# Two lower parts of expert weights on GpSimd during slot placement

## The edit

The lower parts of experts 5 and 6 are computed on GpSimd, at the head of its program in this block, each as soon as ScalarE has that expert's upper part. VectorE computes only that of expert 7, at the same place as before. TensorE waits for both semaphores. (`DVE_EARLY` was not used.)

```diff
-DVE_EARLY = (0, 1, 2)
+POOL_LATE = (EARLY, EARLY + 1)
...
                 @block.gpsimd
                 def _(pool):
+                    for e in POOL_LATE:
+                        pool.wait_ge(ewhi_s, e - EARLY + 1)
+                        pool.tensor_tensor(ew_lo[:, e], ew_raw[:, e], ew_hi[:, e].bitcast(F32), ALU.subtract).then_inc(ewlo_p_s, 1)
                     pool.wait_ge(xn2_out, 16 * NC)
                     pool.wait_ge(ids_done, 1)
...
-                    for e in range(EARLY, E):
+                    for e in range(EARLY + len(POOL_LATE), E):
                         cut_lo(e)
...
                     pe.wait_ge(ewlo_a_s, EARLY)
-                    pe.wait_ge(ewlo_s, E - EARLY)
+                    pe.wait_ge(ewlo_p_s, len(POOL_LATE))
+                    pe.wait_ge(ewlo_s, E - EARLY - len(POOL_LATE))
                     slot_tiles(pe, body)
```

## The program it belongs to

```python
scores = jnp.maximum((x @ gate_W + gate_b) / TEMP, EPS)      # 8 experts
p = jax.nn.softmax(scores, axis=-1)
_, topk_idx = jax.lax.top_k(p, 2)
w = jnp.maximum(p, W_THRES)                                  # then normed over the chosen two
comb = jnp.where(topk_mask, w / total, 0)
y = jnp.einsum('bsd,edf->bsef', x, expert_W) + expert_b      # expert_W: 8 x 512 x 512
out = jnp.einsum('bsef,bse->bsf', y, comb) / 2
```

## The kernel as it stood

| what | value |
|---|---|
| median of three runs | 765.74 us (765.25 to 766.13) |
| profiled execution, its own time | 765.98 us |
| span of the profiled execution | 764.2 us |
| PE busy | 677.5 us (89%) |
| DVE busy | 591.4 us (77%) |
| ACT busy | 461.1 us (60%) |
| POOL busy | 217.9 us (29%) |

### Its profile

One profiled execution on the slowest core, in us unless ns is written; L12 is line 12 of the kernel. 1 busy time (PEld: TensorE's weight loads), 2 busy tenths in 40 slices (PEclk: granted clock), 3 DMA queues, 4 the chain that ended last, 5 costly groups with the idle time before them and its releaser, 6 DMA issues. The chain is left out here.

```text
span 764.2 us, 14783 instructions
## 1 busy us (share of the span) xinstructions
PE 677.5 (89%) x5681; PEld 592.6 (78%) x5682; DVE 591.4 (77%) x959; ACT 461.1 (60%) x758; POOL 217.9 (29%) x197
## 2 busy tenths in 40 slices
PE   2999957999999999999999999799974599999940
PEld 2667726999999999999999999577751388888830
DVE  5568896988889999999989998778878944444466
ACT  4654879988888898889889993545544011111100
POOL 1700000222123123223321332133331356666520
PEclk9899987999999999999999999799996599999985
DMA  8121003101101110111020004951014234445599
GB/s 304 69 83 55 1 0 98 57 30 56 57 30 57 56 57 30 57 57 38 20 67 1 2 2 166 343 213 54 20 49 159 69 124 161 165 161 162 161 377 351
DMA packets 37019, 76.75 MB, mean 100 GB/s; under 512 B 4128, under 2 KB 5408, under 8 KB 36960
## 3 DMA queue, kind: packets, MB, share of 16 engines
q1 hardware_dynamic: 30720, 55.47, 20.8%
q0 software_dynamic: 6240, 20.45, 8.2%
HBM read 57.30 MB, written 18.61 MB: 99 GB/s over the span
## 5 line engine op out<-in xcount | busy, mean ns | idle before, releaser
L829 ACT ACTIVATE sg<-p_s,d_bias 128x512 fp8e4<-128x512 f32 x512 | 299.4, 761 | 39.7 <-PE p_s L1086 39.7
L1199 PE MATMUL p_acc<-uv,sg 128*128 128x195 bf16 x2048 | 257.2, 248 | 2.9 <-DVE sg L885 2.8
L1205 PE MATMUL p_acc<-uv,m 128*128 128x195 bf16 x2048 | 257.2, 248 | 0.0
L1199 PEld LDWEIGHTS p_acc<-uv,sg 128*128 128x128 fp8e4 x2048 | 180.5, 98 | 7.9 <-DVE sg L885 3.7
L1205 PEld LDWEIGHTS p_acc<-uv,m 128*128 128x128 fp8e4 x2048 | 179.9, 97 | 0.3 <-DVE m L890 0.3
L743 POOL TENSOR_TENSOR sums<-sums,scale 128x520 f32<-128x520 f32 x32 | 45.1, 1409 | 335.6 <-DVE sums L901 335.6
L885 DVE SCALAR_TENSOR_TENSOR sg<-sg,adj 128x512 uint32<-128x512 uint32 x128 | 113.6, 888 | 7.6 <-ACT sg L829 7.5
L890 DVE TENSOR_TENSOR m<-sg,adj 128x512 uint32<-128x512 uint32 x128 | 103.2, 807 | 4.4
L1371 ACT ACTIVATE xt_hi<-p_t 128x512 fp32r<-128x512 f32 x39 | 23.3, 598 | 118.7 <-PE p_t L1518 118.7
L901 DVE TENSOR_REDUCE sums<-p_acc 128x130 f32<-128x390 f32 x128 | 69.1, 560 | 23.0 <-PE p_acc L1205 17.4
L1459 DVE TENSOR_TENSOR ring<-p_y,eb_bc 128x512 f32<-128x512 f32 x39 | 27.0, 691 | 73.6 <-issue 47.6
(11 more groups left out here) (245 smaller groups left out, 955.8 us busy)
## 6 DMA issues: line engine op xcount, KB each, us to landing
adj_in<-in_adj_t SPq DMA_DIRECT2D x32, 512.0 KB, 3.6
ew_raw<-in_expert_w SPq DMA_DIRECT2D x8, 1024.0 KB, 14.1
x<-in_x SPq DMA_DIRECT2D x4, 1024.0 KB, 7.8
xn_d<-num SPq DMA_DIRECT2D x4, 1024.0 KB, 4.8
back<-yn_d SPq DMA_DIRECT2D x4, 1024.0 KB, 11.9
back<-yn_d SPq DMA_DIRECT2D x8, 512.0 KB, 9.7
out_x<-x SPq DMA_DIRECT2D x16, 256.0 KB, 4.8
xs<-in_x SPq DMA_DIRECT2D x3, 1024.0 KB, 11.5
```

The lines of the kernel that those rows point to most:

```text
L829: act.activation(sg[:, half % RH, g % GH, j, :], p_s[:, n % 2, :], ACT.Sign, bias=d_bias[:, t, h:h + 1], saturate=False).then_inc(sign_don ...
L1199: pe.matmul(p_acc[:, i, DXX // 2:DXX], sg[:, ring, g, j, here], uv[:, first + j, h, 1].rearrange("p k d -> p (k d)"), start=(first + j == ...
L1205: mm = pe.matmul(p_acc[:, i, 0:DXX // 2], m1[:, ring, g, j, here], uv[:, first + j, h, 0].rearrange("p k d -> p (k d)"), start=False, stop ...
```

## Measured

Change in run time: +0.86%.

| | before | after |
|---|---|---|
| median of five runs | 765.25 us (764.65 to 766.13) | 771.58 us (770.65 to 773.78) |
| profiled execution, its own time | 765.98 us | 771.58 us |
| span of the profiled execution | 764.2 us | 769.8 us |

The ratio is 1.0086, with a 95% interval of 1.0068 to 1.0104: the kernel became slower by 5.2 to 8.0 us. The two profiled executions lie 5.6 us apart.

A forecast was written before the change was run, and what follows sets the result against it. The prediction took one VectorE chain, from slot placement at 584.17 to the first split, to set the end. About 9.0 us of delay there against a 2.95 us gain moved the split +6.0 us: 771.7 us, 8 in 10 between 769.7 and 772.9.

The forecast's parts named there:

- the gain: First split, after two lower parts leave VectorE: from 606.68 only to 603.73, when ScalarE's upper half is done; 2.95 us.
- The hold: Slot placement, 584 to about 593.3: VectorE's small steps wait for the whole of each GpSimd operation running beside them.
- The size of the hold: Slot placement: two GpSimd operations of about 4.60 us each cost VectorE's chain about 9.0 of 9.2 us.
- The expected few steps that slip between: Slot placement: a few VectorE steps slip between GpSimd's operations, so about 9.0 of the 9.2 us are lost.
- The sum: First split and all behind it: from 606.68 to 612.7, +6.0 us.
- GpSimd's own queue: Rival from the experiments, no chance or size given: loss comes behind placement, as GpSimd reaches its gathers later.

## Looking back

### Why the prediction was right

The prediction was that the kernel would get slower, to 771.7 us: GpSimd's two operations would hold up slot placement by about 9.0 us, sparing VectorE two lower parts would give 2.95 us back, and all behind the first split would move by +6.0 us. It measured 771.58 us against 765.25, a ratio of 1.0086 (1.0068 to 1.0104).

The main cause: GpSimd's two subtractions, 4.5 us each, lie from 584.23 to 593.22 over slot placement, the chain of small VectorE steps that assigns the nodes to the experts' slots, and two of VectorE's steps that came while one ran, of 0.19 and 0.23 us before, were held until it ended and took 4.39 and 4.40 us. That excess of 8.37 us is the whole shift of the slot indices, 597.27 to 605.64, and the first gather on GpSimd moved by as much, from 598.36 to 606.73. So it went into the end, less the gain. The first split, VectorE's lower half of the first slot's rows, is where hold and gain meet.

- **The hold.** Its mechanism was right and was read from a stage far away: in the attention stage a step of VectorE on 128x4 took 1.01 us beside a GpSimd operation and ended with it. Three runs here bear it out. With GpSimd's two operations in place and VectorE spared nothing, the kernel took 773.34 us, and the first split came 8.53 us later than before. With one of the two operations on GpSimd, 767.90 us and 2.10 us. With the same columns in eight operations, 768.87 us, and the indices 6.45 us later in place of 8.37: a step is held to the end of the operation that runs, and goes ahead of the next one.
- **The size of the hold** was set at about 9.0 us and measured 8.37. GpSimd's operations took 4.52 us each in place of 4.60, and the first step of placement got in 0.06 us ahead of them; then one step was held by each. The expected few steps that slip between came to one, at the front.
- **The gain** was set at 2.95 us, and the limit on it was right: not the 4.46 us of two lower parts, but the wait until ScalarE has the first slot's upper half. It measured 2.83 us in the changed kernel (8.37 less 5.54). With GpSimd idle there, and ScalarE writing copies of the upper parts in place of the two lower parts, the first split came 2.78 us sooner than before, and the kernel took 763.89 us against 765.44 (0.7 to 3.8 us faster).
- **The sum.** The first split was expected at +6.0 us and moved from 606.68 to 612.22, +5.54 us, the second split by 5.55 us and the span by 5.6 us: behind the first split nothing was lost or won. The difference of 0.5 us to the forecast is the hold, set 0.6 us too high, less the gain, set 0.1 us too high. That the median came within 0.1 us of the forecast is luck: the forecast was counted from 765.74 us, the kernel before came out at 765.25, and the medians lie 6.3 us apart where the two traces lie 5.6 apart.
- **GpSimd's own queue** was no part of it: it was free at 593.22 and waited 13.51 us for the indices before its first gather.

The Trainium skill, page "SBUF — State Buffer", section "Who interferes with whom", states that VectorE's second pair of ports to SBUF, the on-chip memory of the tiles, is shared with GpSimd under an exclusive lock for a whole instruction, and that "Issue order, not op shape, decides who blocks." The traces agree: a first step that started 0.06 us ahead of GpSimd took 0.23 us, and one that started 0.05 us behind it took 4.55 us.

The same section of the Trainium skill states that VectorE's reductions, and its instructions with at most one SBUF input outside the modes that take both pairs of ports, do not contend with GpSimd. The run with eight operations agrees: reductions and steps that read PSUM, the memory into which TensorE writes, took 0.17 to 0.29 us beside GpSimd, as before, while the steps with two SBUF inputs or an SBUF-to-SBUF TENSOR_SCALAR or CAST took 0.48 to 1.24 us. Whether these TENSOR_SCALAR and CAST steps ran in such a mode no run shows.

This fits how little the lower parts that GpSimd computes in the stage before cost VectorE. Timeline of the kernel before, at the last of the five:

```profile
571.74 4.57 POOL L752 TENSOR_TENSOR ew_lo<-ew_raw,ew_hi 128x2048 fp32r<-128x2048 f32 x1 [2.03 <-DVE num L998]
...
573.61 2.48 DVE L1004 TENSOR_TENSOR et_lo<-p_t,et_hi 128x512 fp32r<-128x512 f32 x4 [1.95 <-ACT et_hi L794]
...
576.01 0.34 DVE L683 TENSOR_SCALAR scores<-scores 128x32 f32<-128x32 f32 x1
```

VectorE's four operations there read `p_t`, in PSUM, and one SBUF tile; they took 0.62 us each from start to start while the same GpSimd subtraction ran. The SBUF-to-SBUF TENSOR_SCALAR behind them was held even here: it ended at 576.35, just behind GpSimd's 576.31, and took 0.34 us, where the same step without company took 0.18 us (at 578.89). It came near the end of the subtraction, and so lost only 0.16 us.

### What to carry to other kernels

An idle GpSimd is not a free place for work: in these runs an operation held VectorE steps with two SBUF inputs, and a TENSOR_SCALAR or CAST from SBUF to SBUF, until it ended, so a 0.2 us step took up to 4.55 us. Before moving work there, read what VectorE runs in that stretch and in which of these forms, and whether those steps are on the chain that sets the end; put the work beside VectorE steps that read PSUM or reduce. Where it must lie over a chain of small steps, shorter operations cost less: eight of 1.26 us delayed the chain by 6.45 us, two of 4.5 us by 8.37 us.

### What the runs showed of the hardware

How little decides who waits was not expected: a first step that started 0.06 us ahead of GpSimd, or 0.05 us behind it, changed which steps were held, and moved the delay of the indices between 8.37 and 8.53 us. A held step is recorded as busy, with its wait inside its duration, so VectorE's busy time rose by 4.1 us in the page of the profile though it had less to do; and GpSimd's pieces of 128x512 took 1.26 us where a quarter of the 128x2048 operation is 1.13 us.

The wait may also go the other way. In the kernel before, the first of GpSimd's five earlier lower parts started at 496.39, while a VectorE step with two SBUF inputs ran from 496.17 to 496.85; it took 4.94 us, and the other four, which started beside no such step, 4.57 to 4.62. No run tests this.
